# Routing weights of a batch transposed at once, the first two gates weighted through TensorE, and an early silu table

## What was changed

The eight small transposes of a batch (each 128 x 8 weights) become one of 128 x 64: VectorE writes the normalized weights with the expert as the outer index, one transpose puts expert and token tile on 64 partitions, ScalarE copies 64 x 128 once instead of 8 x 512 twice, and one DMA stores all rows of the batch (64 pieces of 512 bytes) instead of two DMAs (8 pieces of 2 KB each). In the turns that store is now issued after the row of step 15 has been asked for. In the first FFN, steps 0 and 1 of the first batch no longer get their row by DMA and GpSimd: four f32 products on TensorE, with a column of the identity broadcast as the stationary operand, spread a row over 128 partitions in PSUM, and VectorE multiplies the gate by it. ScalarE runs silu on one column early in the first FFN.

```diff
@@ buffers
-            w_rows = carve(2 * 2 * 512).rearrange("p (t a n) -> p t a n", t=2, a=2)
+            w_rows = carve(2 * P).rearrange("p (t n) -> p t n", t=2)
+            w_by_expert = carve(TB * E).rearrange("p (e t) -> p e t", e=E)
-            s_wo = [sem(f"{name}_w_rows_out_{a}") for a in range(2)]
-            w_out = nc.dram_tensor(name + "_w_rows_in_dram", (B, 2, E, 512), F32).ap()
+            s_wo = sem(name + "_w_rows_out")
+            w_out = nc.dram_tensor(name + "_w_rows_in_dram", (B, E, S), F32).ap()
+            s_row = sem(name + "_w_row_on_all")
+            by_product = 2 if first else 0
+            row_bank = (5, 7)
@@ sync
-                    if k % E == 0:
-                        sp.wait_ge(s_wo[k // E], 16 * (t + 1))
+                    if k == 0:
+                        sp.wait_ge(s_wo, 16 * (t + 1))
+                    if i < by_product:
+                        return
                     if i >= RING:
                         sp.wait_ge(s_gw, i - (RING - 1))
-                    row = w_out[t, k // E, k % E, :].unsqueeze(0)
+                    row = w_out[t, k % E, 512 * (k // E):512 * (k // E) + 512].unsqueeze(0)
                     sp.dma_start(w_all[:, i % RING, :], row.broadcast_to([P, 512])).then_inc(s_wa[i % RING], 16)
-                def rows_out(t, a):
-                    sp.wait_ge(s_wt, 2 * t + (a + 1))
-                    sp.dma_start(w_out[t, a], w_rows[0:E, t % 2, a, :]).then_inc(s_wo[a], 16)
+                def rows_out(t):
+                    sp.wait_ge(s_wt, t + 1)
+                    sp.dma_start(w_out[t].rearrange("e (n q) -> (e n) q", q=P), w_rows[0:E * TB, t % 2, :]).then_inc(s_wo, 16)
@@ sync, turn
-                        if not last and k >= 14:
-                            rows_out(t + 1, k - 14)
+                        if not last and k == 15:
+                            rows_out(t + 1)
@@ tensor
-                def weight_rows(p, a):
-                    if a == 0:
-                        pe.wait_ge(s_routed, p + 1)
-                        if p > 0:
-                            pe.wait_ge(s_y, 2 * p)
-                    else:
-                        pe.wait_ge(s_wt, 2 * p + 1)
+                def weight_rows(p):
+                    pe.wait_ge(s_routed, p + 1)
+                    if p > 0:
+                        pe.wait_ge(s_y, 2 * p)
+                    nc.tensor.transpose(ps[0:E * TB, 6, 0:P], w_by_expert.rearrange("p e t -> p (e t)"), ident[:]).then_inc(s_wr, 1)
+
+                def row_on_all(k):
+                    if k == 0:
+                        pe.wait_ge(s_wt, 1)
                     for j in range(4):
-                        last = nc.tensor.transpose(ps[0:E, 6, P * j:P * j + P], w[:, 4 * a + j, :], ident[:])
-                    last.then_inc(s_wr, 1)
+                        one = ident[0:E * TB, TB * k + j:TB * k + j + 1].broadcast_to([E * TB, P])
+                        last = nc.tensor.matmul(ps[:, row_bank[k], P * j:P * j + P], one, w_rows[0:E * TB, 0, :],
+                                                start=(j == 0), stop=True, skip_group_check=True)
+                    last.then_inc(s_row, 1)
-                        if not last and k in (11, 12):
-                            weight_rows(t + 1, k - 11)
+                        if not last and k == 11:
+                            weight_rows(t + 1)
@@ tensor, start of the first FFN
-                             lambda: pe.wait_ge(s_wcr, 1), lambda: weight_rows(0, 0), lambda: gate_up(1, 0, 1), lambda: weight_rows(0, 1),
-                             banks_ready]
+                             lambda: pe.wait_ge(s_wcr, 1), lambda: weight_rows(0), lambda: row_on_all(0), lambda: gate_up(1, 0, 1),
+                             banks_ready, lambda: row_on_all(1)]
@@ tensor, start of the second FFN
-                start = [lambda: transpose(0, 0), lambda: transpose(0, 1), lambda: router(0), lambda: weight_rows(0, 0),
-                         lambda: weight_rows(0, 1), lambda: gate_up(0, 0, 0), lambda: gate_up(1, 0, 1), lambda: pe.wait_ge(s_wt, 2)]
+                start = [lambda: transpose(0, 0), lambda: transpose(0, 1), lambda: router(0), lambda: weight_rows(0),
+                         lambda: gate_up(0, 0, 0), lambda: gate_up(1, 0, 1), lambda: pe.wait_ge(s_wt, 1)]
@@ scalar
-                def rows(p, a):
-                    act.wait_ge(s_wr, 2 * p + (a + 1))
-                    nc.scalar.copy(w_rows[0:E, p % 2, a, :], ps[0:E, 6, :]).then_inc(s_wt, 1)
+                def rows(p):
+                    act.wait_ge(s_wr, p + 1)
+                    nc.scalar.copy(w_rows[0:E * TB, p % 2, :], ps[0:E * TB, 6, 0:P]).then_inc(s_wt, 1)
-                            if k in (11, 12):
-                                rows(t + 1, k - 11)
+                            if k == 11:
+                                rows(t + 1)
-                        lambda: latent_out_high(act, 0), lambda: latent_out_high(act, 1)]
-                    return start, [lambda: rows(0, 0), lambda: rows(0, 1), lambda: silu(0, 0, 0), lambda: turns(turn)]
+                        lambda: latent_out_high(act, 0), lambda: latent_out_high(act, 1),
+                        lambda: nc.scalar.activation(silu_warm, tanh_bias[:, 0:1], ACT.Silu)]
+                    return start, [lambda: rows(0), lambda: silu(0, 0, 0), lambda: turns(turn)]
@@ gpsimd, turn
+                        if i < by_product:
+                            continue
                         pool.wait_ge(s_si, i + 1)
-                        pool.wait_ge(s_wa[i % RING], 16 * (i // RING + 1))
+                        pool.wait_ge(s_wa[i % RING], 16 * (i // RING + (0 if i % RING < by_product else 1)))
+                        if i == by_product:
+                            pool.wait_ge(s_gw, i)
@@ vector
-                        tt(w, w, wide(r7), ALU.mult).then_inc(s_routed, 1)
+                        tt(w_by_expert.rearrange("p e t -> p t e"), w, wide(r7), ALU.mult).then_inc(s_routed, 1)
+                def weighted_here(k):
+                    v.wait_ge(s_si, k + 1)
+                    v.wait_ge(s_row, k + 1)
+                    nc.vector.tensor_tensor(gw[:, k, :], gate[:, k, :], ps[:, row_bank[k], :], ALU.mult).then_inc(s_gw, 1)
                     for k in range(16):
                         i, b = t * 16 + k, k % 2
+                        if i < by_product:
+                            weighted_here(k)
```

More of the change, by code:

```diff
@@ L352, in temporaries @@
                         *(small[:, TB * c:TB * c + TB] for c in range(3)))
+            silu_warm = carve(1)
             t01 = carve(2 * TB * E).rearrange("p (a n) -> p a n", a=2)
@@ L417, in sync @@
                 start = [lambda: load_sync(sp)] if first else []
-                return start + [lambda: rows_out(0, 0), lambda: rows_out(0, 1)], [lambda: turns(turn), end]
+                return start + [lambda: rows_out(0)], [lambda: turns(turn), end]
             def tensor(pe):
@@ L469, in down @@
                     if k == 0:
-                        pe.wait_ge(s_wt, 2 * t + 2)
+                        pe.wait_ge(s_wt, t + 1)
                     if k == E:
@@ L587, in scalar @@
                         lambda: high_half(act, 1), lambda: act.wait_ge(s_c0, 2), tanhs, lambda: high_half(act, 2),
-                        lambda: latent_out_high(act, 0), lambda: latent_out_high(act, 1)]
-                    return start, [lambda: rows(0, 0), lambda: rows(0, 1), lambda: silu(0, 0, 0), lambda: turns(turn)]
-                return start + [tanhs, lambda: rows(0, 0), lambda: rows(0, 1)], [lambda: silu(0, 0, 0), lambda: turns(turn)]
+                        lambda: latent_out_high(act, 0), lambda: latent_out_high(act, 1),
+                        lambda: nc.scalar.activation(silu_warm, tanh_bias[:, 0:1], ACT.Silu)]
+                    return start, [lambda: rows(0), lambda: silu(0, 0, 0), lambda: turns(turn)]
+                return start + [tanhs, lambda: rows(0)], [lambda: silu(0, 0, 0), lambda: turns(turn)]
             def gpsimd(pool):
```

## What the kernel has to compute

```python
weights = _routing_weights(x, Wr, temperature)        # B, T, E = 8 experts, normalized per token
gate = jnp.einsum('btd,edi->beti', x, Wg)
up = jnp.einsum('btd,edi->beti', x, Wu)
h = jax.nn.silu(gate) * up
e_out = jnp.einsum('beti,eid->betd', h, Wd)
out = jnp.einsum('bte,betd->btd', weights, e_out)
...
x = x + 0.5 * _L0_ffn_ref(_layernorm(x), ...)
x = x + _L0_attn_ref(_layernorm(x), ...)
x = x + 0.5 * _L0_ffn_ref(_layernorm(x), ...)
```

## Baseline

| | before |
|---|---|
| time, median of 3 | 1608.86 us (1608.82 to 1608.88) |
| profiled execution, its own time | 1609.97 us |
| its span | 1608.2 us |
| PE busy | 1543.5 us (96%) |
| DVE busy | 1390.0 us (86%) |
| POOL busy | 1302.4 us (81%) |
| ACT busy | 1225.5 us (76%) |
| first FFN, roughly | 0 to 185 us |
| second FFN, roughly | 1450 us to the end |

### One profiled run, no edit

How to read it: one execution, slowest core, us unless ns; L and a number is a source line. 1 busy time by engine, 2 the same in 40 slices (tenths; PEclk the granted TensorE clock), 3 DMA queues, 4 the chain that set the end, 5 groups by cost and what they waited for, 6 DMA issues and landing times.

```text
span 1608.2 us, 47773 instructions
## 1 busy us (share of the span) xinstructions
PE 1543.5 (96%) x19008; PEld 1022.4 (64%) x19008; DVE 1390.0 (86%) x2858; ACT 1225.5 (76%) x1705; POOL 1302.4 (81%) x912
## 2 busy tenths in 40 slices
PE   4999868999999999999999999999999999989999
PEld 2777534666666666666666666666666666656776
DVE  6556688999999999999999999999999998966443
ACT  4443467888888888888888888888888888883442
POOL 2555455999999999999999999999999997764555
PEclk8999989999999999999999999999999999999999
DMA  7333130212121111122121212111121212003444
GB/s 214 105 113 114 47 78 12 51 32 51 32 57 48 49 42 41 41 51 51 32 51 32 51 42 61 42 42 41 47 56 32 51 32 51 22 2 100 126 127 124
DMA packets 65627, 96.15 MB, mean 60 GB/s; under 512 B 11776, under 2 KB 24064, under 8 KB 65152
## 3 DMA queue, kind: packets, MB, share of 16 engines
q1 hardware_dynamic: 62320, 92.18, 21.8%
q10 hardware_dynamic: 3088, 0.92, 0.3%
HBM read 40.24 MB, written 2.36 MB: 26 GB/s over the span
## 4 chain that ended last, share of the span: by engine, by line
PE 79%; DVE 3%; ACT 2%; POOL 2%; issue 2%; DMA 1%; POOLq 0%; SPq 0%; DVEq 0%
PE ps L941 14%; PE ps L915 13%; PE ps L942 13%; PE ps L961 8%; PE ps L963 8%; PE ps L959 7%; PE ps L930 3%; PE ps L478 2%; PE ps L923 2%; PE ps L909 2%; PE ps L908 2%; POOL area L600 1%; DVE area L1074 1%; PE ps L462 1%; PE ps L464 1%
## 5 line engine op out<-in xcount | busy, mean ns | idle before, releaser
L1279 POOL TENSOR_TENSOR area<-area 128x1024 f16<-128x1024 f32 (+1 forms) x512 | 833.2, 1645 | 88.9 <-ACT area L1199 79.2
L1074 DVE TENSOR_REDUCE area<-ps 128x1 f32<-128x512 f32 x1024 | 664.5, 683 | 10.4 <-PE ps L915 7.8
L1197 ACT ACTIVATE area<-ps 128x1024 f16<-128x1024 f32 x512 | 525.1, 1026 | 141.4 <-PE ps L942 141.2
L961 PE MATMUL ps<-cv_all,area 128*128 128x64 f16 x4096 | 457.1, 195 | 0.0
L959 PE MATMUL ps<-cv_all,area 128*128 128x65 f16 x4096 | 455.2, 193 | 0.6 <-POOL area L1279 0.5
L963 PE MATMUL ps<-cv_all,area 128*128 128x65 f16 x4096 | 454.0, 192 | 0.0
L961 PEld LDWEIGHTS ps<-cv_all,area 128*128 128x128 f16 x4096 | 381.7, 97 | 78.9 <-issue 0.3
L959 PEld LDWEIGHTS ps<-cv_all,area 128*128 128x128 f16 x4096 | 384.3, 97 | 59.7 <-issue 8.9
L915 PE MATMUL ps<-area 128*128 128x512 f16 x1024 | 388.9, 380 | 5.6 <-DVE area L1074 5.4
L941 PE MATMUL ps<-area 128*128 128x512 f16 x1024 | 389.2, 380 | 2.2 <-DVE area L1103 0.4
L942 PE MATMUL ps<-area 128*128 128x512 f16 x1024 | 389.4, 380 | 0.0
(11 more groups left out here) (177 smaller groups left out, 2186.3 us busy)
## 6 DMA issues: line engine op xcount, KB each, us to landing
area<-area SPq DMA_DIRECT2D x384, 128.0 KB, 2.7
area<-f_w_rows_in_dram SPq DMA_DIRECT2D x128, 256.0 KB, 3.2
xg<-in_x SPq DMA_DIRECT2D x4, 512.0 KB, 9.6
out_x<-xg SPq DMA_DIRECT2D x3, 512.0 KB, 4.5
area<-in_wup SPq DMA_DIRECT2D x1, 1024.0 KB, 8.9
cs<-in_rope SPq DMA_DIRECT2D x1, 1024.0 KB, 9.6
area<-area SPq DMA_DIRECT2D x64, 2.0 KB
area<-in_wg SPq DMA_DIRECT2D x1, 512.0 KB, 6.7
```

Of the source, the lines that this page charges most:

```text
L961: nc.tensor.matmul(o[:, 0:DH], p_hi[:, s % 4, c:c + P], latents[:, DH + 1:CV], start=False, stop=False, skip_group_check=True)
L1074: nc.vector.tensor_reduce(mx[:, hd, kh, qt:qt + 1], bank, AX.X, ALU.max).then_inc(s_mr, 1)
L1197: nc.scalar.activation(p_hi[:, s % 4, :], sc, ACT.Exp, scale=0.125).then_inc(s_e16, 1)
L1279: nc.gpsimd.tensor_tensor(p_lo[:, s % 4, c0:], src[:, (s // 2) % 2, :], p_hi[:, s % 4, c0:], ALU.subtract).then_inc(s_pp, 1)
```

## Timing with the edit

Faster: a run takes 0.67% less time than it did.

The kernel after takes 1597.74 us, median of 4 runs (1597.20 to 1601.27), against 1608.87 us before (1608.82 to 1609.35, 4 runs): a ratio of 0.9933, 95% interval 0.9921 to 0.9945.

The account below looks back on a forecast made before the run. The weights' trip through DRAM bounds the first FFN's first step, TensorE the turns; 3.6 + 1.5 + 4.7 + 0.8 + 0.9 = 11.5 us, about 11 expected, giving 1598.0 us (1594.5 to 1602.5).

Parts of the forecast that it names:

- The first product with up comes 3.6 us sooner, bounded by VectorE's own norm: Start of first FFN: VectorE weights the gate itself, so its product starts at about 30.75 instead of 34.39, 3.6 us sooner.
- Silu needs no table load there and ends ahead of VectorE: Start of first FFN: silu needs no table load and ends ahead of VectorE's product with up; no separate size.
- TensorE idles 1.2 us instead of 2.66 and so may keep the clock; 1.5 us counted: Start of first FFN: gate 2 runs early, full clock may stay; up to 3 us, half counted, 1.5 us.
- A boundary wins 0.8 us of TensorE: Six batch boundaries: seven of eight transposes go, on the TensorE-bound chain; 0.8 us each, 4.7 us in all.
- 0.8 us for stalls that vanish, over all boundaries: Boundaries: store unsplit, SyncE not blocked for the second half, next batch's first row no later; 0.8 us.
- The store in 64 pieces might come late: Counter-case: store after row 15 delays first rows, 2.5 us for each of seven batches, 17.5 us lost, about 1615 us.
- 0.9 us at the start of the second FFN: Start of second FFN: a group of four transposes goes, at half clock, 0.9 us.

Follow-up runs that it names:

- filler: Kernel before with 20 idle products of 512 columns on TensorE behind the second copy of the first batch's weights; 1607.90 us, ratio 0.9992.

## Afterwards

### Why the prediction was right, and where its steps were off

The prediction was 1598.0 us (1594.5 to 1602.5), faster with 0.93; the kernel takes 1597.74 us. The main cause of the gain of 11.1 us: TensorE lost 0.76 us of small transposes at each of six batch boundaries and 0.32 us each of waiting and copying went with them, 6.5 us in all; at the start of the first FFN the first product with up no longer waits for the weights' way through DRAM, 3.7 us; the second FFN starts 0.7 us sooner. That makes 10.9 us, and in a second pair of executions, one of each kernel, the traces end 10.5 us apart. How much of the start's gain lasts depends on the granted TensorE clock of the execution, as told below: at the fourth product, counted from the weights being ready, it was 5.3 us in the first pair of traces and 4.0 in the second. That the forecast came within 0.3 us is luck in part: the stalls of the boundaries were counted 1.1 us too low, the start of the second FFN 0.2 too high, and the clock's 1.5 us was of the size of what it changed between two executions of one kernel.

- **The first product with up comes 3.6 us sooner, bounded by VectorE's own norm.** Right. From the weights being ready it took 8.54 and 8.52 us in two executions of before, 4.87 and 4.88 in two of after. With the first two rows sent by DMA again and all else kept it took 7.56, and the whole kernel 1600.58 us: 2.7 us of the 3.7 are the product on TensorE in place of the DMA, 1.0 the single transpose, copy and store. The way that this saves took, in the kernel before, 2.0 us from the first store to the first broadcast and 3.4 more until GpSimd began. The Trainium skill, "DMA: Bandwidth & Descriptors", section "Anatomy of one DMA", puts the fixed part of one DMA at about 2.0 us, measured on the GpSimd path, most of it the confirmation of the write; the store of 32 KB in the turns, 1.75 us by SyncE's queue, agrees, and 3.3 us for the same store at the start of the kernel after is above it.
- **Silu needs no table load there and ends ahead of VectorE.** Right, but the early load is worth nothing: with the load of 1.28 us put back behind the copy, silu ended at 28.88 us and VectorE was free at 30.02, in the trace of that kernel.
- **TensorE idles 1.2 us instead of 2.66 and so may keep the clock; 1.5 us counted.** The mechanism did not come true as told: the clock did fall after the change, to half at 28.0 us, while TensorE was busy, and came back at 31.4. The size fits the first pair of traces (fourth product 7.56 us behind the first one instead of 9.15, 1.6 us) and not the second pair (7.57 instead of 7.94, 0.4 us). Over eight traces the half-speed stretch near the start went from none at all to 10.2 us, and two kernels with the very same start had none and 3.4 us of it. The Trainium skill, "TensorE: Matmul & The Clock Gate", section "The HAM clock gate", says that the gate's observation runs free of the kernel, so that the same kernel meets it at another point in each run. The traces agree: the kernel before had 10.2 us at half in one execution and 6.8 in another. Each 3.4 us at half cost 1.1 to 1.3 us between the weights and the fourth product. Where the stretch was 6.8 us, that way took 16.46 us before and 13.75 with the new start (the silu table late), so at an equal stretch the new start is worth 2.7 us there, if it costs the same wherever it falls; the rest of the 5.3 and 4.0 us came with the shorter stretches. Whether the change shortens them is open: with the first rows by DMA and no idle products, three traces had 6.8 to 10.2 us of half speed; with those rows spread by TensorE, four had none to 6.8. That work on TensorE can keep the clock has support, since the kernel before with 20 idle products at its start took 1605.76 to 1607.95 us in seven of 11 executions, where the fastest of 15 without them took 1608.21.
- **A boundary wins 0.8 us of TensorE.** Right: with eight transposes in place of one, the single copy and store kept, a boundary won 0.32 us, with one it won 1.07, so the seven transposes are 0.76 (4.6 us in all, 4.7 counted). A turn is bound by TensorE, 123.41 of 125 us busy before, so all of it came through.
- **0.8 us for stalls that vanish, over all boundaries.** Too small: 0.32 us each, 1.9 us. What could be read before was the wait of 0.26 us for VectorE at every boundary, three times between 42 and 170 us; after, TensorE waits for nothing there, nor does it in the kernel with eight transposes in place of one, so this wait is 0.26 of the 0.32 us. Behind it lay two things: one of the turn's last silus had stood behind the copy of the second half at 68.36 us, and SyncE asked for the next batch's first row only behind the second store, so GpSimd had it at 72.68. Which of the two made the wait was not separated.
- **The store in 64 pieces might come late** (the strongest way to the other side). It cost nothing: issued at 60.61, it had landed by 62.37, and TensorE waited at no boundary. But the row comes with no time to spare: over the six boundaries GpSimd waited 1.17 us each, by the trace for silu at three and for the row at three.
- **0.9 us at the start of the second FFN.** 0.69 to 0.76 in two pairs. The second quartet of transposes went, at half clock; the two rows of before

```profile
1448.24 1.04 PE L451 MATMUL ps<-ident,area 128*8 128x128 f32 x4
...
1449.08 0.63 PE L462 MATMUL ps<-xt_hi,wg_hi 128*128 128x512 f16 x1
```

  show it holding the gate up for 0.84 us. From the weights being ready to that gate it took 3.57 us before and 2.82 after. VectorE is there held by the end of attention, which stands behind these products on TensorE.

What the prediction had no term for is 0.5 us between the end of the first FFN and the start of the second, in code that the change does not touch. It belongs to the execution of before that was profiled first: the repeated one has it too (-0.76 to -1.17 us against the first trace, where the kernel after goes from -8.31 to -8.78). Both shift only near the stretches of attention where the clock is at half for a time, 185 to 255 us and 1420 to 1450 us; between them, over more than 1100 us, the distance stays within 0.07 us (near -1.6 and -9.2). What stays open is the one run of 1601.27 us among the four of after, and 1602.72 among those with the late table: their executions were not traced. Their mean granted clock was lower than that of the others (0.986 against 0.988, 0.985 against 0.987 and 0.988), which points to the clock, though not to a place.

### What to carry to other kernels

A small transpose cost TensorE the same 0.11 us with 8 columns as with 64, so gather small ones into one; in these turns, bound by TensorE, each one saved was won in full, and the copy, store and waits that hung on the second half went with it. Where a value has to reach all partitions soon and its row is in SBUF, spread it by a product with a broadcast identity column and not through DRAM: 2.7 us were won on the first step. It was done only there; in the turns no row that came by DMA held TensorE up. Gains of one to three microseconds at a place where TensorE starts and stops are within what the clock gave and took here from one execution to the next; read them from a fixed point, such as weights ready to first product, and in more than one trace.

### What the runs showed of the hardware

- The same store of 32 KB (64 pieces of 512 bytes), issued by the same line at the same place, landed in 1.8 us in the kernel with the first two rows by DMA (27.34 to 29.17), in 3.3 us in the kernel after (27.02 to 30.32), and in 1.75 us in the turns. It was slow at the start (3.2 to 3.5 us) in all four traces whose kernel has TensorE read the same rows just then, and quick in the one without; one such trace does not show the cause. The longer one cost nothing here.
- Four f32 products of 64 x 128 with a broadcast identity column (8 records) took 1.16 us at full clock, in the kernel with eight transposes in the turns, and 2.08 at half, with the late table; where the clock changed on the way or just behind, 1.26 to 1.73.
- The clock fell from full to half with TensorE at work and not only within a wait: in the kernel after at 28.0 us, 1.6 us behind the end of a wait of 1.36 us, in the repeated execution of before at 32.1 us, 0.4 us behind the end of a wait of 2.67 us, in the kernel with filler at 26.4 us, as a wait of 2.10 us ended. In the first execution of before it fell at 30.7, within a wait of 2.66 us.
